# Output projections summed in two reserved PSUM banks, half of the channels at a time, with new orders inside two attentions

## The chip, the cores and the metric

One Trainium2 chip, 8 cores. Each core works on one batch element and talks to no other. The metric is the device time in microseconds (us) of the slowest core; lower is better.

## What is computed

A row block `x` of 256 x 256 (fp32) passes, for each batch element:

```python
# everything per batch element; H = 16 heads of 16 channels
h = layernorm(x)                                   # norm 0
ca = mha(h, ctx)         # first attention: 77 keys from the context
y = ln(ca @ co_w + co_b + h) * co_g + co_be        # norm 1
sa = mha(y, y)           # second attention: 256 keys of its own
y = ln(sa @ so_w + so_b + y) * so_g + so_be        # norm 2
y = ln(gelu(y @ fi_w + fi_b) @ fo_w + fo_b + y) * fo_g + fo_be   # norm 3
x = x + y
x = x + fp8_linear(layernorm(x))                   # norm 4
x = x + mha(layernorm(x), ctx) @ Wo + bo           # norm 5, third attention, masked, 77 keys
x = x + top2_of_8_experts(layernorm(x))            # norm 6
```

## The kernel before

Everything stays on the chip. The 256 rows are two tiles of 128 ("streams" s = 0, 1 in the norms); the 256 channels are two blocks of 128, eight heads each (also indexed by s in the attentions). PSUM has eight banks: a ring of three for each stream (`bank[s]`, `RING = 3`) and two others, `obank[0]` and `obank[1]`. A job on the ring takes bank `JOB_OF[ph] % 3` and first waits until the job three places before has been read (`free`, L1155). The obanks hold the values' projection, the transposed maxima (`obank[1]`), the weighted sums of each attention, and the second feed-forward product.

The order of all work is one list written by hand, `SCHEDULE` (L150). Each engine runs through that list and issues its own part of each phase, in that order. So a phase's place in the list is its place in each engine's queue. The phases of an attention come from `attention_phases` (L110):

- `mx` (TensorE L1319/L1322, VectorE L946/L948): scores with queries on partitions, and their maxima. `split` (GpSimd L547/L549) splits the maxima in a rounded and a rest part. `mt` (TensorE L1334) transposes one group of maxima into `obank[1]`, and ScalarE (L721) or VectorE (L952) copies it to `max_t`; `on_scalar` says which.
- `vproj` (TensorE L1181): the projection of the values into `obank[0]`, then two copies to `Vx` (ScalarE L670).
- `ex` (TensorE L1351 scores, L1359 minus the maximum; ScalarE L715): the scores with keys on partitions, and exp. `pv` (TensorE L1192): the weighted sums and the sums of weights, eight heads at a time (j = 0 in `obank[0]`, j = 1 in `obank[1]`).
- `o_t` copies a sum bank out (VectorE L960 for j = 0, ScalarE L729 for j = 1), `ot` transposes it (TensorE L1383) and VectorE divides (reciprocals L970, products L974, into `o_n`). `ao_t` transposes back (TensorE L1392); ScalarE (L737, channel block 0) and VectorE (L894, block 1) copy it to `ao`.
- `oproj`: TensorE puts the residual in by a product with the identity (L1406), and adds the output projection (L1181). Then comes the norm: `stats` (VectorE L834, L839), `rstd` (GpSimd L529), `norm` (VectorE L862), `z_t` (TensorE L1220).

`w8_setup` 0 to 2 are steps of VectorE that prepare the fp8 weights; they may stand anywhere ahead of `ffn8`. `KEEP_UP` (L245) counts products of constants (TensorE L1171, tile `busy`) put ahead of some phases, which compute nothing that is used.

The core of `oproj` before:

```python
for s in STREAMS:
    b = free(s, ph)
    ...
    mm(b[:, 0:D], ident, (R if a < 2 else X)[:, s, :], start=True, stop=False)
for s in STREAMS:
    if c.unread(s, ("ao_t", a)):
        eng.wait_ge(*c.reader(s, ("ao_t", a)))
for s in STREAMS:
    b = free(s, ph)
    fill(project(b[:, 0:D], lambda k: ao[:, k, tile(s)], lambda k: W(wo, k, 0, D), first=False), s, ph)
```

Of the kernel before, what the change touches and what calls it, by code (L numbers as in the profile page):

```python
# [19 lines left out]
P = 128  # L20
S, D = 256, 256
# [88 lines left out]
def attention_phases(a):  # L110
# [5 lines left out]
    values = [("vproj", a, s) for s in STREAMS] if a < 2 else []  # L116
# [29 lines left out]
def layernorm(n):  # L146
# [8 lines left out]
    + layernorm(2) + [("z_t", 2), ("ffn1", 0), ("mask_setup",), ("ffn1", 1), ("w8_setup", 2), ("ffn2",)]  # L155
# [9 lines left out]
def jobs_of(ph, s):  # L165

    name = ph[0]
    if name in ("z_t", "ao_t"):

        return ["act" if s == 0 else "dve"]  # L170
    if ph == ("oproj", 2):
        return ["dve" if s == 0 else "act"]
# [4 lines left out]
    return {  # L177
        "ctx": ["act"], "q": ["dve"], "k": ["dve"], "qk": ["dve"], "ks": ["act"], "mx": ["dve"],
        "ot": ["dve"], "oproj": ["dve"], "ffn1": ["act"], "z_fp8": ["dve"], "ffn8": ["act"],
        "router": ["dve"], "expert": ["dve"],  # L180
    }.get(name, [])
# [12 lines left out]
Z_COUNT = {0: 1, 3: 2, 4: 3, 5: 4, 6: 5}  # L194
# [24 lines left out]
def on_scalar(a, g):  # L219

    return g == 0 or a == 1 and g < 3
# [13 lines left out]
for _ph in SCHEDULE:  # L235
# [3 lines left out]
    for _s in STREAMS:  # L239
        for _e in jobs_of(_ph, _s):  # L240
# [5 lines left out]
    ('z_t', 0): (24, 0), ('q', 0): (4, 0), ('mx', 0, 0): (0, 1), ('mt', 0, 0): (2, 0), ('mt', 0, 3): (1, 0),  # L246
    ('ot', 0, 1): (2, 0),
    ('ao_t', 0): (4, 0), ('z_t', 1): (13, 0), ('k', 1): (8, 0), 
# [3 lines left out]
    ('ot', 2, 1): (3, 0), ('ao_t', 2): (5, 0), ('z_t', 6): (13, 0), ('router',): (1, 0),  # L252
# [4 lines left out]
           "fp16_ready", "feat_rounded", "feat_split", "gelu_split", "logits_ready", "expl_ready", "weights_ready",  # L257
# [38 lines left out]
def build(nc, x, ctx_in, mask0, mask1, mask1_t, weights, w8_t, cols, rows, router_t, router_b, b_experts,  # L296
          constants, out):
    ex = ExitStack()
    with ex:
# [199 lines left out]
        def _(eng):  # L499
# [21 lines left out]
            for ph in SCHEDULE:  # L521
# [48 lines left out]
                for s in STREAMS:  # L570
# [7 lines left out]
                    elif n in (1, 2):  # L578
# [3 lines left out]
                        if c.unread(s, ("oproj", ATT_OF_NORM[n])):  # L582
                            eng.wait_ge(*c.reader(s, ("oproj", ATT_OF_NORM[n])))
# [16 lines left out]
        def _(eng):  # L600
# [6 lines left out]
            for ph in SCHEDULE:  # L607
# [55 lines left out]
                elif name == "vproj" and ph[1] < 2:  # L663
                    a = ph[1]
                    kt = ATT[a]["kt"]
                    np_ = P if kt == 2 else NK
                    if ph[2] == 1:
                        eng.wait_ge(v_full, a + 1)
                        for s in STREAMS:
                            a_.activation(Vx[a][s][0:np_, 0:kt, :, 0:HD], obank[0][0:np_, s * S:s * S + kt * P].rearrange("p (t h d) -> p t h d", t=kt, d=HD),  # L670
                                          ACT.Copy).then_inc(v_copied, 1)
                elif name == "vproj":
# [46 lines left out]
                elif name == "mt" and on_scalar(*ph[1:]):  # L719
                    eng.wait_ge(max_turned, 4 * ph[1] + ph[2] + 1)  # L720
                    a_.activation(max_t[:, ph[2], :], obank[1][:, 0:S], ACT.Copy).then_inc(max_copied, 1)  # L721
# [44 lines left out]
                elif name == "ex_hi":  # L766

                    for s in STREAMS:
                        if c.news("o_full", s, 1):
                            eng.wait_ge(sems["o_full"][s], 1)  # L770
# [5 lines left out]
                elif name == "x_copy":  # L776
# [9 lines left out]
                    b = bank[s][JOB_OF["oproj", 2] % RING]  # L786
                    a_.activation(X[:, s, :], b[:, 0:D], ACT.Copy).then_inc(c.counted("act_read", s), 1)
# [11 lines left out]
        def _(eng):  # L799
# [5 lines left out]
            def source(n, s):  # L805

                if n in ATT_OF_NORM:
                    return bank[s][JOB_OF["oproj", ATT_OF_NORM[n]] % RING][:, 0:D]
                return obank[s][:, 0:D] if n == 3 else X[:, s, :]
# [9 lines left out]
            for ph in SCHEDULE:  # L819
                name = ph[0]  # L820
                if name == "stats":
                    for s in STREAMS:
                        if ph[1] == 0:
                            eng.wait_ge(x_in, 16)
                        elif ph[1] in ATT_OF_NORM:
                            job = JOB_OF["oproj", ATT_OF_NORM[ph[1]]]
                            if c.news("bank_full", s, job + 1):
                                eng.wait_ge(sems["bank_full"][s], job + 1)
                        elif ph[1] == 3:
                            if c.news("o_full", s, 1):  # L830
                                eng.wait_ge(sems["o_full"][s], 1)
# [21 lines left out]
                elif name == "norm":  # L853
                    n = ph[1]
                    for s in STREAMS:
# [5 lines left out]
                        else:  # L861
                            v.tensor_scalar(Z[:, s, :], source(n, s), mv[:, s, 0:1], rstd[:, s:s + 1], ALU.subtract, ALU.mult).then_inc(  # L862
                                c.counted("dve_read" if n in (1, 2) else "z_ready", s), 1)
# [86 lines left out]
                elif name == "mt" and not on_scalar(*ph[1:]):  # L950
                    eng.wait_ge(max_turned, 4 * ph[1] + ph[2] + 1)
                    v.tensor_copy(max_t[:, ph[2], :], obank[1][:, 0:S]).then_inc(max_copied, 1)  # L952
# [23 lines left out]
                elif name == "x_copy":  # L976

                    s = 0
                    b = bank[s][JOB_OF["oproj", 2] % RING]
                    v.tensor_copy(X[:, s, :], b[:, 0:D]).then_inc(c.counted("dve_read", s), 1)  # L980
# [14 lines left out]
                elif ph == ("w8_setup", 1):  # L995
                    setup(v.tensor_copy(small, f8))
                    setup(v.tensor_scalar(mag, raw8, FP8_MAX, -FP8_MAX, ALU.min, ALU.max))
# [3 lines left out]
                elif ph == ("w8_setup", 2):  # L1001
# [104 lines left out]
                elif name == "b_experts":  # L1106
                    for s in STREAMS:
                        eng.wait_ge(sems["bias_full"][s], 1)
                        eng.wait_ge(*c.own(s))
                        if c.unread(s, ("oproj", 2)):  # L1110
                            eng.wait_ge(*c.reader(s, ("oproj", 2)))
# [30 lines left out]
        def _(eng):  # L1142
# [55 lines left out]
            for ph in SCHEDULE:  # L1198
                name = ph[0]
                if name in ("ctx", "q", "k", "qk", "ks", "qs", "ex", "oproj", "ffn1", "expert"):  # L1200
# [6 lines left out]
                elif name in ("z_t", "z_fp8"):  # L1207
                    n = 4 if name == "z_fp8" else ph[1]
                    for s in STREAMS:
# [4 lines left out]
                        if n in (1, 2):  # L1214
                            if c.unread(s, ("oproj", ATT_OF_NORM[n])):
                                eng.wait_ge(*c.reader(s, ("oproj", ATT_OF_NORM[n])))
                        elif c.news("z_ready", s, Z_COUNT[n]):
# [20 lines left out]
                elif name == "vproj" and ph[1] < 2:  # L1238
                    a, s = ph[1:]
# [4 lines left out]
                    for t in range(at["kt"]):  # L1244
                        np_ = NK if at["ctx"] else P
                        left = (lambda k: ctx_t[:, k, 0:NK]) if at["ctx"] else (lambda k: feat[:, k, tile(t)])
                        last = project(obank[0][0:np_, s * S + t * P:s * S + (t + 1) * P], left, lambda k: W(at["w"] + "v", k, s * P, (s + 1) * P))
                    if s == 1:
# [46 lines left out]
                elif name == "mx":  # L1295
# [5 lines left out]
                    for s in STREAMS:  # L1301
                        keep_up(s, ph, free(s, ph))
                        if c.unread(s, ks):
# [273 lines left out]
```

## Time and profile before

| what | value |
|---|---|
| median of 3 runs | 136.57 us (136.56 to 136.57) |
| the profiled execution's own time | 136.56 us |
| its span, slowest core (core 1) | 134.7 us |
| spans of the 8 cores | 133.9 to 134.7 us |
| TensorE busy | 125.5 us (93%) |
| VectorE busy | 83.2 us (62%) |
| ScalarE busy | 61.8 us (46%) |

The span runs from the first to the last instruction of a core; 1.86 us of the execution's time lie around it. Line numbers are those of the kernel before. PE is TensorE, PEld its weight loads, DVE VectorE, ACT ScalarE, POOL GpSimd, SP the queue that issues most transfers. In the timeline, a row merges like instructions: its duration reaches from the first start to the last end, and a matmul's end lies later than the start of the next one, as matmuls are pipelined. An fp32 matmul has two records.

### The profile page before, as it was taken

To read this page: it belongs to the slowest core of one execution; us is meant where nothing else is said; L and a number is where in the kernel's file an instruction comes from. 1 tells how busy PE (TensorE), PEld (TensorE's weight loads), DVE (VectorE), ACT (ScalarE), POOL (GpSimd) and SP (SyncE) were. 2 spreads that over 40 slices of the span, in tenths; PEclk is the share of its full clock that TensorE was granted. 3 is DMA by queue.
4 is the path that set the end of the run, shared out by engine and by line. 5 is a ranking of instruction groups with operands and counts; after the bars stand their busy time and mean duration, and the time that the engine had idled before them with its cause. 6 is when DMAs were issued, how large, how long until landed. Compare 5 with 4: busy or idle time off the path is not lost.

```text
span 134.7 us, 2655 instructions; the slowest of 8 cores (133.9 to 134.7 us)
## 1 busy us (share of the span) xinstructions
PE 125.5 (93%) x998; PEld 103.6 (77%) x998; DVE 83.2 (62%) x250; ACT 61.8 (46%) x137; POOL 49.7 (37%) x93
## 2 busy tenths in 40 slices
PE   6987999999999999998999998899999999999990
PEld 6877986488898776646979997799787658887680
DVE  2426275356356985547584999763284386669872
ACT  4324537659377288753345804557414452050100
POOL 8600433605998551000380002426012699840000
PEclk9999999999999999999999999999999999999999
DMA  3999999830000008900000000000000000000002
GB/s 108 168 313 251 303 363 317 282 122 0 0 0 0 7 0 287 342 1 0 0 0 5 0 0 0 0 5 0 2 0 0 5 0 0 0 0 0 5 0 78
DMA packets 3920, 9.98 MB, mean 74 GB/s; under 512 B 1247, under 2 KB 2244, under 8 KB 3268
## 3 DMA queue, kind: packets, MB, share of 16 engines
q1 hardware_dynamic: 3764, 9.80, 23.0%
q8 instruction: 8, 0.13, 0.4%
q10 hardware_dynamic: 144, 0.02, 0.2%
q14 instruction: 4, 0.03, 0.1%
HBM read 9.55 MB, written 0.26 MB: 73 GB/s over the span
## 4 chain that ended last, share of the span: by engine, by line
PE 61%; DVE 24%; issue 4%; ACT 3%; POOL 3%; DMA 3%; DVEq 0%; POOLq 0%; ACTq 0%
PE ring L1181 11%; PE ring L1171 6%; PE obank L1192 5%; PE ring L1292 5%; PE ring L1287 4%; PE ring L1319 3%; PE ring L1351 3%; PE ring L1359 3%; DMA X<-in_x 3%; PE ring L1220 2%; PE obank L1181 2%; DVE stats L834 2%; PE obank L1334 2%; PE ring L1322 2%; PE ring L1406 2%
## 5 line engine op out<-in xcount | busy, mean ns | idle before, releaser
L1171 PE MATMUL ring<-busy 128*128 128x256 f32 x154 | 26.1, 316 | 1.8 <-POOL busy L502 1.1
L1171 PEld LDWEIGHTS ring<-busy 128*128 128x128 f32 x154 | 22.2, 212 | 3.0 <-POOL busy L502 1.1
L715 ACT ACTIVATE probs<-ring 77x512 f32<-77x512 f32 (+1 forms) x32 | 17.4, 593 | 6.8 <-PE ring L1359 6.5
L948 DVE TENSOR_REDUCE mxv<-ring 128x2 f32<-128x512 f32 x16 | 9.9, 684 | 1.9 <-PE ring L1322 1.9
L658 ACT ACTIVATE q_hi<-ring,col 128x256 fp32r<-128x256 f32 (+1 forms) x12 | 5.1, 426 | 11.8 <-PE ring L1181 11.5
L529 POOL TENSOR_TENSOR rstd<-mv,half_neg 128x1 f32<-128x1 f32 x6 | 3.3, 552 | 19.1 <-DVE mv L839 19.1
L547 POOL CAST mpad<-mxv 128x8 fp32r<-128x8 f32 x12 | 2.4, 197 | 21.3 <-DVE mxv L946 15.8
L566 POOL TENSOR_TENSOR w_lo<-w,w_hi 128x512 fp32r<-128x512 f32 x8 | 10.2, 1304 | 0.0
L921 DVE SCALAR_TENSOR_TENSOR q_lo<-ring,col,q_hi 128x256 fp32r<-128x256 f32 (+1 forms) x12 | 4.9, 418 | 7.9 <-ACT q_hi L658 7.7
L531 POOL TENSOR_TENSOR rstd<-mv,half_neg 128x2 f32<-128x2 f32 x4 | 2.8, 701 | 18.1 <-DVE mv L846 18.1
L946 DVE TENSOR_REDUCE mxv<-ring 128x4 f32<-128x308 f32 x16 | 6.8, 472 | 4.2 <-PE ring L1319 3.9
L1287 PE MATMUL ring<-q_hi,sel 128*128 128x256 f32 (+1 forms) x48 | 9.4, 292 | 0.0
L1292 PE MATMUL ring<-q_lo,sel 128*128 128x256 f32 (+1 forms) x48 | 9.1, 286 | 0.1
L1192 PE MATMUL obank<-probs,Vx 77*17 77x256 f32 (+1 forms) x128 | 8.3, 382 | 0.2 <-ACT probs L715 0.2
L1351 PE MATMUL ring<-Qs,Ks 64*77 64x256 f32 (+1 forms) x64 | 7.6, 315 | 0.2 <-DVE mxv L948 0.2
L1181 PE MATMUL ring<-feat,w 128*128 128x256 f32 x32 | 7.6, 386 | 0.2
L952 DVE CAST max_t<-obank 128x256 fp32r<-128x256 f32 x7 | 3.0, 424 | 7.6 <-PE obank L1334 7.6
L591 POOL TENSOR_TENSOR w_lo<-w,w_hi 128x512 fp32r<-128x512 f32 x6 | 7.5, 1287 | 0.0
L1287 PEld LDWEIGHTS ring<-q_hi,sel 128*128 128x128 f32 x48 | 7.2, 190 | 0.3
L1292 PEld LDWEIGHTS ring<-q_lo,sel 128*128 128x128 f32 x48 | 7.0, 189 | 0.5 <-DVE q_lo L921 0.5
L1359 PE MATMUL ring<-max_t,sel_max 64*77 64x256 f32 (+1 forms) x64 | 6.7, 285 | 0.4
L1181 PEld LDWEIGHTS ring<-feat,w 128*128 128x128 f32 x32 | 5.8, 190 | 1.3 <-issue 0.5
(215 smaller groups left out, 295.0 us busy)
## 6 DMA issues: line engine op xcount, KB each, us to landing
w<-in_weights SPq DMA_DIRECT2D x4, 1024.0 KB, 11.6
w<-in_weights SPq DMA_DIRECT2D x6, 256.0 KB, 8.5
w<-in_weights SPq DMA_DIRECT2D x2, 768.0 KB, 11.8
row<-in_rows SPq DMA_DIRECT2D x1, 1408.0 KB, 9.4
X<-in_x SPq DMA_DIRECT2D x1, 256.0 KB, 3.7
w_raw<-in_w_t SPq DMA_DIRECT2D x1, 256.0 KB
out<-X SPq DMA_DIRECT2D x2, 128.0 KB, 1.8
ctx_raw<-in_ctx SPq DMA_DIRECT2D x1, 77.0 KB
```

The source lines that it names most:

```text
L566: g.tensor_tensor(w_lo[:, split_cols(i)], w[:, split_cols(i, SPLIT_FIRST)], w_hi[:, split_cols(i)].bitcast(F32), ALU.subtract).then_inc(ex ...
L591: g.tensor_tensor(w_lo[:, split_cols(i)], w[:, split_cols(i, SPLIT_FIRST)], w_hi[:, split_cols(i)].bitcast(F32), ALU.subtract).then_inc(ff ...
L715: a_.activation(probs[s][0:np_, 2 * (gb % 2) + row_half(s, ph[3]), :], b[0:np_, :], ACT.Exp, scale=QSCALE).then_inc(c.counted("act_read", ...
L946: ins = v.tensor_reduce(mxv[:, gr, :, p, :], scores[:, :, :, 0:NK], AX.X, ALU.max)
L948: ins = v.tensor_reduce(mxv[:, gr, :, p, ph[2] // 2 % 2], b[:, :].rearrange("p (t k) -> p t k", t=TT), AX.X, ALU.max)
L1171: mm(b[:, 0:2 * P], busy[:, 0:P], busy[:, :], start=True, stop=True)
L1181: last = mm(o, left(k), right(k), start=first and k == 0, stop=end and k == n - 1)
L1192: last = mm(obank[j][32 * g:32 * g + HD + 1, s * S:(s + 1) * S], Vx[a][s][0:np_, t, 4 * j + g, :], src, start=t == 0 and s == 0, stop=t == ...
L1287: mm(b[:, j * wide:(j + 1) * wide], sel[:, 2 * key, hp, :], q_hi[s][:, int(key), 0:wide], start=first and j == 0, stop=True, skip_group_ch ...
L1292: last = mm(b[:, j * wide:(j + 1) * wide], sel[:, 2 * key + 1, hp, :], q_lo[s][:, int(key), 0:wide], start=False, stop=True, skip_group_ch ...
L1351: mm(b[0:np_, h * S:(h + 1) * S], Ks[a][s][rows, 2 * j + h, t * P:t * P + np_], Qs[s][rows, 2 * j + h, :], start=a != 2 and h == 0, stop=T ...
L1359: last = mm(b[0:np_, h * S:(h + 1) * S], sel_max[rows, h, 0:np_], max_t[rows, gr, :], start=False, stop=True, skip_group_check=True)
```

## The change

It has five parts.

1. **Output projections.** All three go to `obank[s]` and no longer to the ring. The residuals become phases `resid` of their own: that of s = 0 ahead of `ot` 1, that of s = 1 behind it. The projection goes by halves k of the channels: it waits for the copy of half 0 alone, adds it for both streams, then waits for half 1. The ring loses one job for each attention. `z_ready` takes the place of `dve_read` for norms 1 and 2, and `x_copied` is a new signal between the copies of x, the transposed weights (`w_t`) and the biases of the experts.
2. **Fillers.** In `KEEP_UP`, `ot` 1 goes from 2, 4 and 3 to 0, 1 and 0, `ao_t` from 4, 5 and 5 to 1, 2 and 2 (first, second and third attention), and the two ahead of the first attention's `mt` 0 go.
3. **First attention.** All four `mx` come ahead of the exps. The maxima are transposed two groups at a time (four products, then two copies by one engine: ScalarE for groups 0 and 1, VectorE for 2 and 3). VectorE copies the values.
4. **Second attention.** The values' projection comes in pieces of one stream and one tile, the second stream's pieces around exp (0, 0); its copies to `Vx` stand behind exp (1, 0); `mx` 5 comes ahead of exp (1, 0); `mt` 2 ahead of `mx` 7; `mt` 3 behind `pv` (1, 1); `ot` 0 ahead of `pv` 2. The VectorE steps `w8_setup` come in four pieces, and all but the last are done ahead of `ot` 0.
5. **Third attention.** The products that lay the mask's biases come ahead of the waits for queries and keys, in `mx`.

```diff
@@ attention_phases
+    values = [[("vproj", a, s, t) for t in range(ATT[a]["kt"])] for s in STREAMS] if a < 2 else [[], []]
+    copied = [("v_copy", a)] if a < 2 else []
-    if ctx:
-        scores = maxima(0) + split(0) + maxima(1) + split(1) + values + maxima(2) + split(2) + mt(0) + ex(0, 0) + mt(1) + maxima(3) + split(3)
-        scores += ex(0, 1) + mt(2) + ex(1, 0) + mt(3) + ([("b_split",)] if a == 2 else []) + ex(1, 1) + pv(0, 0, 1)
+    if a == 0:
+        scores = maxima(0) + split(0) + maxima(1) + split(1) + maxima(2) + split(2) + values[0] + maxima(3) + split(3) + values[1] + mt(1)
+        scores += ex(0, 0, 1) + copied + mt(3) + ex(1, 0, 1) + pv(0, 0, 1)
         scores += [("o_t", a, 0)] + pv(1, 0, 1) + [("ot", a, 0)]
@@
     else:
-        scores = maxima(1) + values[:1] + maxima(3) + split(1) + maxima(4) + mt(0) + ex(0, 0) + values[1:] + maxima(6) + split(2)
-        scores += mt(1) + ex(1, 0) + maxima(5) + ex(0, 1) + maxima(7) + split(3) + mt(2) + ex(1, 1) + pv(0, 0) + ex(2, 0) + pv(0, 1)
-        scores += pv(1, 0) + mt(3) + ex(3, 0) + [("w8_setup", 0)] + pv(1, 1) + [("o_t", a, 0)] + ex(2, 1) + ex(3, 1) + pv(2, 0, 1)
-        scores += [("ot", a, 0), ("w8_setup", 1)] + pv(3, 0, 1)
-    return stack + scores + [("o_t", a, 1), ("ot", a, 1), ("ao_t", a), ("oproj", a)]
+        scores = maxima(1) + values[0] + maxima(3) + split(1) + maxima(4) + mt(0) + values[1][:1] + ex(0, 0) + values[1][1:] + maxima(6) + split(2)
+        scores += mt(1) + maxima(5) + ex(1, 0) + copied + ex(0, 1) + mt(2) + maxima(7) + split(3) + [("w8_setup", 0)] + ex(1, 1)
+        scores += pv(0, 0) + ex(2, 0) + pv(0, 1) + pv(1, 0) + ex(3, 0) + pv(1, 1) + mt(3) + [("w8_setup", 1), ("o_t", a, 0), ("w8_setup", 2)]
+        scores += ex(2, 1) + ex(3, 1) + [("ot", a, 0)] + pv(2, 0, 1) + pv(3, 0, 1)
+    return stack + scores + [("o_t", a, 1), ("resid", a, 0), ("ot", a, 1), ("resid", a, 1), ("ao_t", a), ("oproj", a)]
@@ helpers
 def on_scalar(a, g):
-    return g == 0 or a == 1 and g < 3
+    return g < (2, 3, 1)[a]
+def turned_with(a, g):
+    return (g - 1, g) if a == 0 else (g,)
@@ VectorE
+                elif ph == ("v_copy", 0):
+                    eng.wait_ge(v_full, 1)
+                    for s in STREAMS:
+                        v.tensor_copy(Vx[0][s][0:NK, 0, :, 0:HD], obank[0][0:NK, s * S:s * S + P].rearrange("p (h d) -> p h d", d=HD)).then_inc(v_copied, 1)
@@ TensorE, mt
+                    for i, gr in enumerate(new):
+                        for t in range(TT):
+                            last = mm(obank[1][:, tile(2 * i + t)], mpad[:, gr, t, :], ident_r[:, :], start=True, stop=True)
@@ TensorE, resid and oproj
+                elif name == "resid":
+                    a, s = ph[1:]
...
+                    for t in STREAMS:
+                        if c.news(f"o_read_{s}", t, a + 1):
+                            eng.wait_ge(sems[f"o_read_{s}"][t], a + 1)
+                    mm(obank[s][:, 0:D], ident, (R if a < 2 else X)[:, s, :], start=True, stop=False, skip_group_check=True)
                 elif name == "oproj":
...
+                    for k in range(KC):
+                        if c.unread(k, ("ao_t", a)):
+                            eng.wait_ge(*c.reader(k, ("ao_t", a)))
+                        for s in STREAMS:
+                            last = mm(obank[s][:, 0:D], ao[:, k, tile(s)], W(wo, k, 0, D), start=False, stop=k == KC - 1, skip_group_check=True)
```

## Rows read from the trace of the kernel before

**Rows 1.** The page: its first line, its busy times, the granted clock in 40 slices.

```profile
span 134.7 us, 2655 instructions; the slowest of 8 cores (133.9 to 134.7 us)
...
PE 125.5 (93%) x998; PEld 103.6 (77%) x998; DVE 83.2 (62%) x250; ACT 61.8 (46%) x137; POOL 49.7 (37%) x93
...
PEclk9999999999999999999999999999999999999999
```

**Rows 2.** The timeline, first attention: start us, us, what [idle before].

```profile
17.28 1.10 PE L1181 MATMUL obank<-w,ctx_t 128*77 128x128 f32 x8
...
18.31 0.64 PE L1319 MATMUL ring<-Ks,Qs 64*128 64x78 f32 x8
...
19.59 0.39 ACT L721 ACTIVATE max_t<-obank 128x256 fp32r<-128x256 f32 x1 [0.74 <-PE obank L1334]
...
20.52 1.08 ACT L715 ACTIVATE probs<-ring 77x512 f32<-77x512 f32 x2 [0.55 <-PE ring L1359]
...
24.67 1.92 PE L1192 MATMUL obank<-probs,Vx 77*17 77x256 f32 x32
...
24.77 1.08 ACT L715 ACTIVATE probs<-ring 77x512 f32<-77x512 f32 x2 [0.39 <-PE ring L1359]
```

**Rows 3.** The timeline, first attention's end and its output projection.

```profile
26.93 0.48 PE L1171 MATMUL ring<-busy 128*128 128x256 f32 x2
...
27.25 0.61 PE L1383 MATMUL ring<-const,o_t 128*128 128x128 f32 x4
...
28.32 0.66 PE L1392 MATMUL ring<-const,o_n 128*128 128x128 f32 x4
...
28.80 0.47 ACT L737 ACTIVATE ao<-ring,col 128x256 f32<-128x256 f32 x1 [1.43 <-PE ring L1392]
...
28.82 1.03 PE L1406 MATMUL ring<-R,const 128*128 128x256 f32 x4
...
29.02 0.48 DVE L894 TENSOR_SCALAR ao<-ring,col 128x256 f32<-128x256 f32 x1 [0.56 <-PE ring L1392]
...
29.68 1.93 PE L1181 MATMUL ring<-w,ao 128*128 128x256 f32 x8
...
30.79 0.43 DVE L834 BATCH_NORM_STATS2 stats<-ring 128x6 f32<-128x256 f32 x1 [1.28 <-PE ring L1181]
...
31.27 0.19 DVE L839 BATCH_NORM_AGGREGATE mv<-stats 128x2 f32<-128x9 f32 x1
...
31.66 0.43 DVE L834 BATCH_NORM_STATS2 stats<-ring 128x6 f32<-128x256 f32 x1 [0.20 <-PE ring L1181]
```

**Rows 4.** The timeline, second attention, its scores and weighted sums.

```profile
48.13 0.66 ACT L670 ACTIVATE Vx<-obank 128x256 f32<-128x256 f32 x2
...
49.60 2.22 ACT L715 ACTIVATE probs<-ring 128x512 f32<-128x512 f32 x4 [0.28 <-PE ring L1359]
...
54.99 0.42 DVE L952 CAST max_t<-obank 128x256 fp32r<-128x256 f32 x1 [2.36 <-PE obank L1334]
...
55.66 3.29 ACT L715 ACTIVATE probs<-ring 128x512 f32<-128x512 f32 x6 [0.78 <-PE ring L1359]
...
56.35 0.75 DVE L960 COPY o_t<-obank 128x256 f32<-128x256 f32 x2
...
57.54 1.11 PE L1192 MATMUL obank<-probs,Vx 128*17 128x256 f32 x16 [0.21 <-ACT probs L715]
...
59.17 1.06 PE L1192 MATMUL obank<-probs,Vx 128*17 128x256 f32 x16
```

**Rows 5.** The timeline, second attention's end.

```profile
60.79 0.71 PE L1383 MATMUL ring<-const,o_t 128*128 128x128 f32 x4
...
61.59 0.43 DVE L1000 CAST w_large<-w_f 128x512 f32<-128x512 fp8e4 x1
...
62.05 0.28 DVE L970 RECIPROCAL recip<-ring 128x8 f32<-128x8 f32 x2
...
62.64 0.66 PE L1392 MATMUL ring<-const,o_n 128*128 128x128 f32 x4 [0.55 <-DVE o_n L974]
```

More of the change, by code:

```diff
@@ L978, in _ @@
                     s = 0
-                    b = bank[s][JOB_OF["oproj", 2] % RING]
-                    v.tensor_copy(X[:, s, :], b[:, 0:D]).then_inc(c.counted("dve_read", s), 1)
+                    v.tensor_copy(X[:, s, :], obank[s][:, 0:D]).then_inc(c.counted("x_copied", s), 1)
                 elif name == "mask_setup":
@@ L1243, in _ @@
                         eng.wait_ge(obank_zero, 2)
[L1244 to L1248, printed above, removed]
+                    np_ = NK if at["ctx"] else P
+                    left = (lambda k: ctx_t[:, k, 0:NK]) if at["ctx"] else (lambda k: feat[:, k, tile(t)])
+                    last = project(obank[0][0:np_, s * S + t * P:s * S + (t + 1) * P], left, lambda k: W(at["w"] + "v", k, s * P, (s + 1) * P))
+                    if s == 1 and t == at["kt"] - 1:
                         last.then_inc(v_full, 1)
@@ L1302, in _ @@
                         keep_up(s, ph, free(s, ph))
+                    if a == 2:
+                        for s in STREAMS:
+                            mm(free(s, ph)[:, 0:2 * TT * NKP], ident_r[:, :], bias_qk[:, :, :].unsqueeze(2).to_broadcast([P, TT, 2, NKP]),
+                               start=True, stop=True, skip_group_check=True)
+                    for s in STREAMS:
                         if c.unread(s, ks):
@@ L1306, in _ @@
                             eng.wait_ge(*c.reader(s, ("qs", a, i)))
-                    if a == 2:
-                        for s in STREAMS:
-                            mm(free(s, ph)[:, 0:2 * TT * NKP], ident_r[:, :], bias_qk[:, :, :].unsqueeze(2).to_broadcast([P, TT, 2, NKP]),
-                               start=True, stop=True, skip_group_check=True)
                     for q in range(TT):
@@ L1331, in _ @@
                     keep_up(0, ph, obank[1])
-                    eng.wait_ge(max_split, n + 1)
-                    for t in range(TT):
-                        last = mm(obank[1][:, tile(t)], mpad[:, ph[2], t, :], ident_r[:, :], start=True, stop=True)
-                    last.then_inc(max_turned, 1)
+                    eng.wait_ge(max_split, n + len(new))
+                    for i, gr in enumerate(new):
+                        for t in range(TT):
+                            last = mm(obank[1][:, tile(2 * i + t)], mpad[:, gr, t, :], ident_r[:, :], start=True, stop=True)
+                    last.then_inc(max_turned, len(new))
                 elif name == "ex":
@@ L1397, in _ @@
                     weights_of(wo)
-                    for s in STREAMS:
-                        b = free(s, ph)
-                        if a < 2:
-                            if c.news("resid_ready", s, a + 1):
-                                eng.wait_ge(sems["resid_ready"][s], a + 1)
-                        elif c.news("x_biased", s, 3):
-                            eng.wait_ge(sems["x_biased"][s], 3)
-                        mm(b[:, 0:D], ident, (R if a < 2 else X)[:, s, :], start=True, stop=False)
-                    for s in STREAMS:
-                        if c.unread(s, ("ao_t", a)):
-                            eng.wait_ge(*c.reader(s, ("ao_t", a)))
-                    for s in STREAMS:
-                        b = free(s, ph)
-                        fill(project(b[:, 0:D], lambda k: ao[:, k, tile(s)], lambda k: W(wo, k, 0, D), first=False), s, ph)
+                    for k in range(KC):
+                        if c.unread(k, ("ao_t", a)):
+                            eng.wait_ge(*c.reader(k, ("ao_t", a)))
+                        for s in STREAMS:
+                            last = mm(obank[s][:, 0:D], ao[:, k, tile(s)], W(wo, k, 0, D), start=False, stop=k == KC - 1, skip_group_check=True)
+                            if k == KC - 1:
+                                last.then_inc(c.counted("o_full", s), 1)
                 elif name == "ffn1":
```

98 lines of the change are left out of this document (48 added, 50 removed), and 2 rows, old and new, of the table KEEP_UP.

## The prediction

> **What bounds the kernel now.** I read the page first, then the chain that ended last, then the timeline of each stretch that the diff touches. The page shows TensorE busy for 93% of the span at its full clock, 2.4 GHz, in every slice [rows 1]. That share misleads: some of it is fillers, products of constants. So what counts is not TensorE's work but the waits that the fillers cover, and those I read from the timeline. The reader is to see two kinds. In the first attention every exp comes after a transposed maximum: the idle times ahead of ScalarE's exps (0.55 and 0.39 us for the first and the last pair [rows 2]) are waits for that loop of four engines. At each attention's end is a chain without any parallel work: copy, transpose, divide, transpose back, copy, project, statistics [rows 3, 5].
>
> The profiled execution took 136.56 us, 0.01 under the median of 136.57; its span is 134.7, with 1.86 us around it [rows 1]. The sum is made against 136.56.
>
> **Output projections (three times).** Before, the two residual products start at 28.82, right behind the transposes back, and the projection starts at 29.68 [rows 3]. The copies it needs end at 29.27 (ScalarE) and 29.50 (VectorE) [rows 3]. So the projection waits for the residuals and not for the copies: they cost 29.68 - 28.82 = 0.86 us, 0.43 each. After, half 0 can start at the end of ScalarE's copy plus about 0.08 for the signal: 29.35 on the old times, 1.03 behind the start of `ao_t`. Each product of the projection takes about 0.43 to 0.44 (four in 1.93, which ends with a drain of some 0.17) [rows 3]. By halves, stream 0 is full after three products, stream 1 after four: 29.35 + 3 x 0.44 + 0.15 = 30.82, and 31.26. Before, stream 1 was full at 29.68 + 1.93 = 31.61 and stream 0 two products of 0.44 earlier, at 30.73, just ahead of the two statistics at 30.79 and 31.66 [rows 3]. So stream 0 is 0.1 later and stream 1 0.35 earlier. But VectorE takes them one behind the other: statistics, then the aggregate from 31.27 to 31.46, then the next statistics [rows 3], at least 0.70 per stream. Stream 1's statistics can't start before 30.79 + 0.10 + 0.70 = 31.59, and before they started at 31.66. Of 0.35 us, 0.07 is left, and this is the term: -0.07 in each attention. Bounds: 0 (stream 0's delay decides) to -0.35 (it doesn't, for stream 0's chain runs ahead on GpSimd).
>
> **Residuals in place of fillers.** In the first attention `resid` 0 (0.43) stands where two fillers took 27.25 - 26.93 = 0.32 [rows 3]. The transposes that end the chain start 0.11 later, and VectorE's divide follows them. `resid` 1 and one filler take some 0.55 to 0.6 behind those transposes, and four fillers took about the same there; the divide ends at nearly the same time, so `ao_t` is late by 0.11 in all (bounds 0 and 0.3). In the third attention three fillers are replaced by 0.43, a tie, and behind them five by one residual and two fillers, a tie within 0.05. With -0.07 the third attention gives 0, first attention +0.04 from these two parts. The waits for `x_copied`, the new signal, come several us behind the copies; nothing is queued behind them that they could hold.
>
> **First attention, pairs.** On TensorE, the stretch from 17.28 on gets: `mx` 2, half the values, `mx` 3, the other half, then four transposing products where two stood. Before, the first copy of a maximum started at 19.59 [rows 2]. It is now later by one `mx` (0.64 with its drain, about 0.5 back to back [rows 2]) and two more products (0.2), and earlier by two fillers (0.32, as at the end [rows 3]): +0.4 to +0.5, so at about 20.05. From copy to first exp it is 20.52 - 19.59 = 0.93 [rows 2]: the first exp at 20.98, 0.46 late. Then the four pairs of exps: before they lie at 20.52 to 25.85 in 5.33 us, although four pairs of 1.08 are 4.3 us; the rest is idle [rows 2]. After, groups 0 and 1 are both there before the second pair; only between the second and the third pair may a gap of some 0.3 stay, for the second turning and VectorE's copy. The last exp ends at 20.98 + 4.3 + 0.3, less the overlap of neighbours (0.1 each), so near 25.3 to 25.4, and 0.45 earlier than before. The weighted sums ran 24.67 to 26.59 with TensorE never idle in them [rows 2]; they now start 0.8 earlier, and wait for the last exp, not the other way. That adds 0.1. Term: -0.55 (bounds: +0.5 if all gaps stay and the late start is paid in full, -1.0 if ScalarE runs with no gap at all). VectorE's two copies of values take the idle time ahead of the second turning, so they cost nothing; without that cover they would cost up to 0.66, by ScalarE's row for the wider pair [rows 4].
>
> First attention: -0.55 + 0.11 - 0.07, about -0.5.
>
> **Second attention.** Its end first. The last transposes of `ot` start at 60.79, but VectorE's reciprocals start at 62.05 and `ao_t` at 62.64, after 0.55 of idle TensorE [rows 5]. What held them is the last of five `w8_setup` steps, at 61.59 [rows 5], each step 0.46 from the next (62.05 - 61.59). In the first attention the same path is 28.32 - 27.25 = 1.07 long [rows 3]; here 62.64 - 60.79 = 1.85 [rows 5]. ScalarE's second copy sets the second half of these transposes (0.71 in place of 0.61), so allow 0.2 more: 1.27. The five steps now stand around `o_t` 0, in time in which VectorE had nothing: its copies there run 56.35 to 57.10 [rows 4], and `ot` 0 comes only behind `pv` 2, which ends at 58.65. Gain: 1.85 - 1.27 = 0.58.
>
> What goes against it lies further up. ScalarE's exp (0, 0) now stands behind a piece of values on TensorE (half of the 1.10 us that eight such records take [rows 2]), so it is some 0.35 late; the copies to `Vx` (0.66 [rows 4]) now come between exp (1, 0) and exp (0, 1). Before, these exps ran 49.60 to 51.82 without a gap [rows 4], so exp (0, 1) is 0.66 later. But ScalarE was idle 0.78 ahead of 55.66 [rows 4], and exp (3, 0) no longer stands behind `mt` 3, so the lateness is gone by then. New is that `mt` 3 comes behind `pv` (1, 1): its copy (0.42 at 54.99 before [rows 4]) ends near 56.3, and exp (2, 1) needs it. That lands exp (2, 1) near 56.8, as before (the second of three pairs in 3.29 from 55.66 [rows 4]). Next, `ot` 0 is put ahead of `pv` 2. Its input is ready after `mt` 3's copy, one `w8_setup` step (0.46) and the two copies (0.75 [rows 4]): 57.5, where `pv` 2 started at 57.54 before [rows 4]. From there TensorE has the same three pieces in another order, and ends them at about 60.2, as before. Term: 0 (bounds -0.5, if `ot` 0 finds its data early and only the last exp binds; +0.7, if the 0.66 isn't made good). With the projection: -0.58 - 0.07, rounded to -0.6.
>
> **Mask products in the third attention.** They cost nothing and give nothing: the timeline has no TensorE idle ahead of them, for the queries are copied long before. `resid`, signals and ring: one job fewer leaves every wait for a free bank where it was or earlier, but `mx` 7 of the second attention, which now waits until `mx` 5 is read; VectorE reduces these in a row anyway, and that is some 0.1 us, inside the bounds above.
>
> Sum: -0.5 - 0.6 + 0 = -1.1, so 136.56 - 1.1 = **135.5 us**.
>
> **Rivals.**
>
> 1. *Second attention gives back its gain*: the late exps and the late `mt` 3 push the last `pv` by about 0.6, which cancels the 0.58. For it: three things now stand ahead of exp (2, 1) on three engines. Against: 0.78 idle. Time: 136.56 - 0.5 = 136.1.
> 2. *The loops close better than I sum*: ScalarE gapless in the first attention (-1.0) and `pv` 3 bound by the last exp (-0.2 more). Time: 134.9.
> 3. *The pairs don't close the gaps*: ScalarE waits as before, so the late first exp stays (+0.46 and +0.04), and only the second attention gains. Time: 136.4 to 136.5, no change.
> 4. *Slower, by ScalarE's order in both attentions*: rival 3, and the 0.66 of values' copies stays as well: +0.5 + 0.66 - 0.6, at 137.1. It decides from the point at which the last exp of the second attention ends over 0.6 us later, measured from that attention's start. Against it speaks the same idle time.
> 5. *The clock falls*: a new idle of about 0.5 us stands between `ao_t` and the projection, with fewer fillers around it. Before, TensorE was idle for 0.55 us ahead of `ao_t` in the second attention [rows 5], and the clock stayed full [rows 1], which speaks against it. If it fell to 1.2 GHz for just the projection, 1.93 us would become 3.9 [rows 3]: +1.9 once, 137.4. The Trainium skill ("TensorE: Matmul & The Clock Gate", "A second HAM failure mode: psum-queue depth-cycling") says that short idle times between groups of products can make the clock swing between its levels. By that rule the time would be this rival's; the trace before does not agree so far, with its 0.55 us idle at full clock.
>
> **How the numbers follow.** Chances: forecast 0.48, rival 1 0.20, rival 2 0.08, rival 3 0.10, rival 4 0.10, rival 5 0.04. A measurement of this kernel tells 0.2% (0.27 us) from no change. Faster: 0.48 + 0.20 + 0.08 = 0.76; same 0.10; slower 0.14. The range goes from 134.6 (rival 2 with a projection's bound of -0.35 in one attention) to 136.7 (rival 3 with 0.2 for its bound), which leaves out rivals 4 and 5. The forecast's own range is 135.1 to 135.9.
>
> **What would show it.** Right: VectorE's reciprocals of the second attention's end start within 0.5 us of the transposes, and `ao_t` follows at 1.3 us; the exps of the first attention start 0.4 later and end 0.4 earlier, nearly joined; the projection starts 1.0 behind `ao_t`, and stream 1's statistics follow stream 0's aggregate at once, with no wait for TensorE. Wrong: ScalarE idle before several exps of the first attention; the last `pv` of the second later against the start of its scores; a granted clock under 1.0; or stream 1's norm early by the full 0.35.

## The result and the profile after

The changed kernel takes 134.56 us (median of 4 runs, 134.52 to 135.41), the kernel before 136.57 beside it. The ratio is 0.9858, 95% interval 0.9836 to 0.9880: 1.4% or 2.0 us less. The forecast was 135.5, right in direction, with a little over half of the gain (1.1 of 2.0 us); the time lies 0.04 us under the low end of its range. The profiled execution took 134.59 us, with a span of 132.8. Some executions of some kernels here run with one or more cores at a lower clock and take up to 152 us; each ratio leaves these out, a median with its extremes does not, and the rows of e3 come from core 0, which kept its clock.

The page after, its first line, busy times and granted clock, against [rows 1]: the same share of TensorE, the same full clock, 19 TensorE instructions fewer.

```profile
span 132.8 us, 2620 instructions; the slowest of 8 cores (132.0 to 132.8 us)
...
PE 123.2 (93%) x979; PEld 101.6 (76%) x979; DVE 82.4 (62%) x251; ACT 60.7 (46%) x136; POOL 50.6 (38%) x93
...
PEclk9999999999999999999999999999999999999999
```

To find where the 2.0 us come from, I compare intervals between the same landmarks, since all later starts shift.

| stretch | before, us | after, us | difference | forecast |
|---|---|---|---|---|
| first scores to first transpose of the sums, first attention | 10.25 | 9.49 | -0.76 | -0.55 |
| from there to `ao_t` | 1.80 | 1.98 | +0.18 | +0.11 |
| `ao_t` to the second attention's first projection | 6.62 | 6.49 | -0.13 | -0.07 |
| second attention, first scores to last weighted sum | 18.80 | 18.37 | -0.43 | 0 |
| from there to `ao_t` | 2.41 | 1.79 | -0.62 | -0.58 |
| `ao_t` to the first feed-forward product | 6.62 | 6.43 | -0.19 | -0.07 |
| third attention, `pv` to `ao_t` | 3.93 | 4.05 | +0.12 | 0 |
| third attention, `ao_t` to the aggregate of stream 1 | 3.81 | 3.63 | -0.18 | -0.07 |

The differences add up to -2.01 us, so the whole gain lies in these stretches.

The first attention's timeline after, against [rows 2]. ScalarE's eight exps are one merged row of 4.20 us, without a gap, where before each pair waited 0.27 to 0.55 us. They start 0.44 later and end at 25.16 in place of 25.85.

```profile
20.96 4.20 ACT L721 ACTIVATE probs<-ring 77x512 f32<-77x512 f32 x8 [0.27 <-PE ring L1363]
...
25.77 0.66 PE L1387 MATMUL ring<-const,o_t 128*128 128x128 f32 x4
```

Its output projection, against [rows 3]. The projection (L1418) starts 1.10 us behind `ao_t` in place of 1.36, after 0.44 us in which it waits for ScalarE's copy of half 0. Stream 0's statistics come 2.67 behind `ao_t` (2.47 before); stream 1's follow at 31.00, right behind the aggregate and without a wait for TensorE, 3.25 behind `ao_t` (3.34 before). Its aggregate, which closes the statistics, comes at 31.43, 3.68 behind `ao_t` (3.81 before).

```profile
27.75 0.66 PE L1396 MATMUL ring<-const,o_n 128*128 128x128 f32 x4
...
28.23 0.47 ACT L744 ACTIVATE ao<-ring,col 128x256 f32<-128x256 f32 x1 [1.61 <-PE ring L1396]
...
28.85 1.96 PE L1418 MATMUL obank<-w,ao 128*128 128x256 f32 x8 [0.44 <-ACT ao L744]
...
30.42 0.43 DVE L834 BATCH_NORM_STATS2 stats<-obank 128x6 f32<-128x256 f32 x1 [1.49 <-PE obank L1418]
...
30.89 0.19 DVE L839 BATCH_NORM_AGGREGATE mv<-stats 128x2 f32<-128x9 f32 x1
...
31.00 0.39 DVE L834 BATCH_NORM_STATS2 stats<-obank 128x6 f32<-128x256 f32 x1
```

The second attention, against [rows 4, 5]. Its first scores are the landmark for all times in it; in the kernel before they start at 41.43:

```profile
41.43 0.74 PE L1322 MATMUL ring<-Ks,Qs 64*128 64x256 f32 x8
```

After, they start at 40.73, so 0.70 is added to a time below to set it beside one of before. `mt` 3's copy at 55.14 holds TensorE for 0.15 us (55.62) and ScalarE for 0.77; `ot` 0 runs at 56.52 with no wait, and all 32 products of `pv` 2 and 3 follow in one piece. The reciprocals come 0.45 behind the last transposes, not 1.26.

```profile
40.73 0.74 PE L1324 MATMUL ring<-Ks,Qs 64*128 64x256 f32 x8
...
50.38 1.12 ACT L721 ACTIVATE probs<-ring 128x512 f32<-128x512 f32 x2
...
55.14 0.42 DVE L953 CAST max_t<-obank 128x256 fp32r<-128x256 f32 x1 [2.30 <-PE obank L1338]
...
55.48 0.42 DVE L1001 CAST w_small<-w_f 128x512 f32<-128x512 fp8e4 x1
...
55.62 0.50 PE L1363 MATMUL ring<-max_t,sel_max 64*128 64x256 f32 x4 [0.15 <-DVE max_t L953]
...
55.94 0.76 DVE L966 COPY o_t<-obank 128x256 f32<-128x256 f32 x2
...
56.16 2.06 ACT L721 ACTIVATE probs<-ring 128x512 f32<-128x512 f32 x4 [0.77 <-PE ring L1363]
...
56.52 0.73 PE L1387 MATMUL ring<-const,o_t 128*128 128x128 f32 x4
...
57.18 1.92 PE L1198 MATMUL obank<-probs,Vx 128*17 128x256 f32 x32
...
59.69 0.69 PE L1387 MATMUL ring<-const,o_t 128*128 128x128 f32 x4
...
60.14 0.48 DVE L976 RECIPROCAL recip<-ring 128x8 f32<-128x8 f32 x2 [0.97 <-PE ring L1387]
...
60.89 0.60 PE L1396 MATMUL ring<-const,o_n 128*128 128x128 f32 x4
```

### The profile page after: what moved, and what is told of

It reads as the page before. It is cut to its first block, busy times and chain, and to the rows that moved or that the text cites. A ratio compares the mean times of both kernels' runs of the same rounds, so it can differ in the third digit from the quotient of the medians.

```text
span 132.8 us, 2620 instructions; the slowest of 8 cores (132.0 to 132.8 us)
## 1 busy us (share of the span) xinstructions
PE 123.2 (93%) x979; PEld 101.6 (76%) x979; DVE 82.4 (62%) x251; ACT 60.7 (46%) x136; POOL 50.6 (38%) x93
## 4 chain that ended last, share of the span: by engine, by line
PE 54%; DVE 22%; POOL 11%; ACT 4%; issue 4%; DMA 3%; DVEq 0%; POOLq 0%
POOL w_lo L575 8%; PE ring L1187 7%; PE ring L1177 5%; PE ring L1294 5%; PE ring L1289 4%; PE obank L1198 4%; PE ring L1321 3%; DVE Z L862 3%; DMA X<-in_x 3%; PE obank L1187 3%; PE ring L1363 2%; PE ring L1223 2%; PE obank L1418 2%; PE ring L1355 2%; PE ring L1324 2%
## 5 line engine op out<-in xcount | busy, mean ns | idle before, releaser
L1177 PE MATMUL ring<-busy 128*128 128x256 f32 x137 | 24.0, 322 | 1.8 <-POOL busy L511 1.1
L1177 PEld LDWEIGHTS ring<-busy 128*128 128x128 f32 x137 | 20.2, 214 | 2.7 <-POOL busy L511 1.1
L1418 PE MATMUL obank<-w,ao 128*128 128x256 f32 x24 | 5.9, 388 | 1.3 <-ACT ao L744 1.3
```

The source lines that it names most:

```text
L1177: mm(b[:, 0:2 * P], busy[:, 0:P], busy[:, :], start=True, stop=True)
L1418: last = mm(obank[s][:, 0:D], ao[:, k, tile(s)], W(wo, k, 0, D), start=False, stop=k == KC - 1, skip_group_check=True)
```

## The experiments

All kernels ran beside the kernel before, and each ratio is against those executions of it. "The stretch of the sums" is the time from the second attention's first scores to the end of its last weighted sum, in the profile: 18.80 us before, 18.37 after.

### e3: the first attention's order undone

```diff
-        scores = ... maxima(2) + split(2) + values[0] + maxima(3) + split(3) + values[1] + mt(1)
-        scores += ex(0, 0, 1) + copied + mt(3) + ex(1, 0, 1) + pv(0, 0, 1)
+        scores = ... values[0] + values[1] + copied + maxima(2) + split(2) + mt(0) + ex(0, 0) + mt(1) + maxima(3) + split(3)
+        scores += ex(0, 1) + mt(2) + ex(1, 0) + mt(3) + ex(1, 1) + pv(0, 0, 1)
-    return (g - 1, g) if a == 0 else (g,)
+    return (g,)
+    ('mt', 0, 0): (2, 0)    # KEEP_UP; and the values copied by ScalarE, group 1 of the maxima by VectorE
```

> The changed kernel with the first attention's scores in the old order: one group of maxima turned at a time, values ahead of the third scores, copied by ScalarE, two fillers ahead of the first turning. Theory A: the pairs took the idle time out of ScalarE's exps, 0.75 us by the two profiles: 135.2 to 135.4 us, and ScalarE again idle 0.3 to 0.5 us ahead of each pair of exps. Rival B (the first attention's gain is from its output projection): under 0.3 us slower.

Measured: ratio 0.9906 (0.9891 to 0.9920), some 0.65 us above the changed kernel by the ratios (136.57 x 0.0048) and 0.88 by the medians. ScalarE on core 0, exps only:

```profile
20.11 1.08 ACT L727 ACTIVATE probs<-ring 77x512 f32<-77x512 f32 x2 [0.54 <-PE ring L1364]
...
24.36 1.08 ACT L727 ACTIVATE probs<-ring 77x512 f32<-77x512 f32 x2 [0.39 <-PE ring L1364]
```

The idle times of before are back (0.54 ahead of the first pair and 0.39 ahead of the last). Theory A holds: from the first scores to the first transpose this kernel takes 10.25 us, as before the change, and so 0.76 more than the changed one. Which of the four moves (pairs of maxima, values later, copies on VectorE, two fillers less) gives how much was not separated.

### e4: the projections alone

```diff
# kept: projections in the sum banks, residual phases, fewer fillers at ot 1 and ao_t, the mask's products
# both attentions and the w8_setup steps in the old order; of the second attention:
+        scores = maxima(1) + values[0] + maxima(3) + split(1) + maxima(4) + mt(0) + ex(0, 0) + values[1] + copied + maxima(6) + split(2)
+        scores += mt(1) + ex(1, 0) + maxima(5) + ex(0, 1) + maxima(7) + split(3) + [] + mt(2) + ex(1, 1) + pv(0, 0) + ex(2, 0) + pv(0, 1)
```

> The kernel before with nothing but the output projections changed (sum banks, halves, residuals in the waits, fewer fillers) and the mask products ahead of the waits; both attentions in the old order. Theory A: -0.13 us for each projection, less 0.18 and 0.07 us for residuals that take longer than the fillers did: 136.2 to 136.5 us. Rival B: the 0.9 us that the forecast missed is here, three times 0.3: about 135.6 us.

Measured: ratio 0.9996 (0.9988 to 1.0005): no difference. The part that the change is named after gives nothing by itself, so theory B is out. The mask's products ran only in this company. In its profile VectorE's reciprocals still stand behind the last step of `w8_setup`, 1.24 us behind the transposes, so what the new residuals cost or save in that attention is hidden behind the steps; this run can't show it.

```profile
60.69 0.70 PE L1388 MATMUL ring<-const,o_t 128*128 128x128 f32 x4
...
61.47 0.43 DVE L1007 CAST w_large<-w_f 128x512 f32<-128x512 fp8e4 x1
...
61.93 0.28 DVE L977 RECIPROCAL recip<-ring 128x8 f32<-128x8 f32 x2
```

### e5 and e2: the fp8 steps alone, and the fp8 steps undone

```diff
# in the kernel before
-        ... ex(3, 0) + [("w8_setup", 0)] + pv(1, 1) + [("o_t", a, 0)] + ... + [("ot", a, 0), ("w8_setup", 1)] + pv(3, 0, 1)
+        ... + split(3) + [("w8_setup", 0)] + ... + pv(1, 1) + [("w8_setup", 1), ("o_t", a, 0), ("w8_setup", 2)] + ... + [("ot", a, 0)] + pv(3, 0, 1)
```

> The kernel before with only the preparing steps of the fp8 weights moved to where the change has them (first pair ahead of the last scores' exps, one ahead of the first copy of sums, four behind it). Theory A: they were all that held the last divide, so the reciprocals start 0.4 us behind the last transposes and the time is 0.55 to 0.6 us less, 136.0 us. Rival B: the step ahead of the copy of sums delays something else, or the transposes' other input is late: under 0.3 us.

Measured: median 135.99, the kernel before beside it 136.70; ratio 0.9940 (0.9899 to 0.9981), so 0.3 to 1.4 us less. That is too wide to size the term; the profile does it. The reciprocals come 0.47 us behind the transposes, `ao_t` 1.16, and from the last weighted sum to `ao_t` it takes 1.73 us in place of 2.41, 0.68 less:

```profile
61.97 0.71 PE L1384 MATMUL ring<-const,o_t 128*128 128x128 f32 x4
...
62.44 0.48 DVE L970 RECIPROCAL recip<-ring 128x8 f32<-128x8 f32 x2 [1.41 <-PE ring L1384]
...
63.13 0.66 PE L1393 MATMUL ring<-const,o_n 128*128 128x128 f32 x4
```

The forecast's term of 0.58 has the right cause and is a little small for this edit. The undoing in the changed kernel (`w8_setup` 0, two steps, ahead of `o_t` 0; `w8_setup` 1 and 2, five steps, behind `ot` 0) shows something else:

> The changed kernel with the preparing steps of the fp8 weights (w8_setup) back where they were, one pair ahead of the first copy of sums and five behind the first divide. Theory A: they hold VectorE's last divide of the second attention again, by about 0.6 us or more (the sums now end earlier against VectorE, so up to 1.2): 135.2 to 135.8 us, reciprocals over 1 us behind the last transposes. Rival B: the steps were off the path, and the 0.6 us came from the reordered exps: within 0.2 us of 134.56.

Measured: ratio 0.9882 (0.9869 to 0.9894), +0.33 by the ratios and +0.45 by the medians. Its interval touches that of the changed kernel, and the time lies between what theories A and B say; the profile says where it goes.

```profile
55.91 0.43 DVE L999 CAST w_f<-w_mag 128x512 fp8e4<-128x512 f32 x1
...
56.38 0.75 DVE L966 COPY o_t<-obank 128x256 f32<-128x256 f32 x2
...
56.95 0.74 PE L1387 MATMUL ring<-const,o_t 128*128 128x128 f32 x4 [0.38 <-DVE o_t L966]
...
60.04 0.43 DVE L1006 CAST w_large<-w_f 128x512 f32<-128x512 fp8e4 x1
...
60.12 0.70 PE L1387 MATMUL ring<-const,o_t 128*128 128x128 f32 x4
...
60.65 0.41 DVE L976 RECIPROCAL recip<-ring 128x8 f32<-128x8 f32 x2 [0.18 <-PE ring L1387]
```

The last step starts at 60.04 and the reciprocals at 60.65, 0.53 behind the transposes: it hardly holds them. `ot` 0 is so early here (56.95) that all five steps fit in behind it. From the last weighted sum to `ao_t` it takes 1.79 us, as in the changed kernel. The cost is ahead of that: two steps in place of one stand before the copies of sums, `ot` 0 now waits 0.38 us for the copy, and the stretch of the sums is 18.75 us, 0.38 more. So two parts of the change each free the last divide, and either would do.

### e6, e7, e9: the second attention's order undone, one move back, one move alone

```diff
# e6: the scores in the old order, steps at their new places.  e7: only ot 0 back behind pv 2.
# e9: e6, but
-        ... ex(2, 1) + ex(3, 1) + pv(2, 0, 1) + [("ot", a, 0)] + pv(3, 0, 1)
+        ... ex(2, 1) + ex(3, 1) + [("ot", a, 0)] + pv(2, 0, 1) + pv(3, 0, 1)
```

> The changed kernel with the second attention's scores in the old order (values whole, copied ahead of exp (1, 0), mt 2 behind mx 7, mt 3 ahead of exp (3, 0), ot 0 behind pv 2), the preparing steps left at their new places. Theory A: the second attention lost 0.43 us from its first scores to its last weighted sum by order alone: 134.95 to 135.05 us, and pv (0, 0) is 10.9 us behind the first scores in place of 10.4. Rival B: the order gives nothing and only the steps count: 134.6.

> The changed kernel with ot 0 of the second attention behind pv 2 again and nothing else. Theory A: TensorE then waits about 0.1 to 0.3 us ahead of pv 2 for the exp (2, 1), a wait that ot 0 now fills, and ends the sums that much later: 134.7 to 134.85 us. With the steps already done the divide isn't held. Rival B: the last exp sets the end either way: 134.56.

> The kernel of e6 (second attention's scores in the old order, steps at their new places) with one difference: ot 0 ahead of pv 2. Theory A: e6 and e7 end their sums at the same place, so the new order of the scores alone gives nothing; what gives is ot 0 in TensorE's wait for exp (2, 1). Then this run ends its sums 0.3 to 0.4 us earlier than e6 and is as fast as the changed kernel within 0.1 us: 134.6 to 134.7. Rival B: it takes both, as ScalarE's exps are 0.1 us later in the old order: half of it, about 134.85.

Measured: e6 135.09 (ratio 0.9883, 0.9843 to 0.9924), e7 135.07 (0.9869, 0.9834 to 0.9904), e9 134.67 (0.9858, 0.9837 to 0.9879). The intervals overlap, so the place is read from TensorE's timeline. First e6, then e7 (its first scores start at 40.70), then e9:

```profile
40.68 0.74 PE L1324 MATMUL ring<-Ks,Qs 64*128 64x256 f32 x8
...
56.78 1.11 PE L1198 MATMUL obank<-probs,Vx 128*17 128x256 f32 x16 [0.21 <-ACT probs L721]
...
57.83 0.66 PE L1387 MATMUL ring<-const,o_t 128*128 128x128 f32 x4
...
58.41 1.06 PE L1198 MATMUL obank<-probs,Vx 128*17 128x256 f32 x16
```

```profile
56.76 1.12 PE L1198 MATMUL obank<-probs,Vx 128*17 128x256 f32 x16 [0.21 <-ACT probs L721]
...
58.39 1.06 PE L1198 MATMUL obank<-probs,Vx 128*17 128x256 f32 x16
```

```profile
41.05 0.74 PE L1324 MATMUL ring<-Ks,Qs 64*128 64x256 f32 x8
...
56.87 0.66 PE L1387 MATMUL ring<-const,o_t 128*128 128x128 f32 x4
...
57.46 1.92 PE L1198 MATMUL obank<-probs,Vx 128*17 128x256 f32 x32
```

With `ot` 0 behind `pv` 2, TensorE waits 0.21 us for an exp ahead of `pv` 2, and the stretch of the sums is 18.79 us in the old order (e6) and 18.75 in the new (e7). With `ot` 0 in front it is 18.33 in the old order (e9) and 18.37 in the new (the changed kernel). So this one move is worth 0.46 us in the old order and 0.38 in the new. Theory A of e9 holds, e6's time is 0.04 above its theory A, and e7's 0.2 above its own (134.7 to 134.85). Pieces of values, later copies, `mx` 5, `mt` 2 and `mt` 3 together add nothing that can be seen: e9, with none of them, is as fast as the changed kernel. What they gain early (`pv` (0, 0) is 0.44 earlier after the first scores) is lost at exp (2, 1), which waits for the copy of `mt` 3.

### e10: the fillers put back

```diff
-    ('ot', 0, 1): (0, 0), ('ao_t', 0): (1, 0), ('ot', 1, 1): (1, 0), ('ao_t', 1): (2, 0), ('ot', 2, 1): (0, 0), ('ao_t', 2): (2, 0)
+    ('ot', 0, 1): (2, 0), ('ao_t', 0): (4, 0), ('ot', 1, 1): (4, 0), ('ao_t', 1): (5, 0), ('ot', 2, 1): (3, 0), ('ao_t', 2): (5, 0)
```

> The changed kernel with all fillers that the change took from ot 1 and ao_t put back. Theory A: the fillers now stand between the residuals and the transposes and delay those: ot 1 by about 0.25 to 0.4 us, ao_t by up to 0.35 us, three times: 135.3 to 136.2 us, the clock full as before. Rival B: the clock is what suffers from fewer fillers, and with them the time is no worse: 134.56.

Measured: ratio 0.9997 (0.9975 to 1.0018), 1.9 us above the changed kernel: all of its gain, and more than theory A gave it (136.2 at most). The third attention's end shows it:

```profile
110.28 0.60 PE L1409 MATMUL obank<-X,const 128*128 128x256 f32 x2
...
110.52 0.70 PE L1177 MATMUL ring<-busy 128*128 128x256 f32 x3
...
111.75 0.95 PE L1177 MATMUL ring<-busy 128*128 128x256 f32 x5
...
112.53 0.60 PE L1396 MATMUL ring<-const,o_n 128*128 128x128 f32 x4
```

From the first transposes to `ao_t` it takes 2.69 us (109.84 to 112.53), in the changed kernel 1.97 (108.80 to 110.77). In the first attention the same stretch is 0.53 longer (2.51), and in the second the one from the last weighted sum 0.62 (2.41): 1.87 us with the third's 0.72. Fillers and residuals together are longer than the waits they stand in. The granted clock is full in both (0.998 to 1.000 on each core here), so fewer fillers cost nothing in clock.

### e11 and e1: the projection's order

```diff
# e11 waits for both halves, then goes stream by stream.  e1:
-                    for k in range(KC):
-                        if c.unread(k, ("ao_t", a)): eng.wait_ge(*c.reader(k, ("ao_t", a)))
-                        for s in STREAMS:
+                    for s in STREAMS:
+                        for k in range(KC):
+                            if c.unread(k, ("ao_t", a)): eng.wait_ge(*c.reader(k, ("ao_t", a)))
                             last = mm(obank[s][:, 0:D], ao[:, k, tile(s)], W(wo, k, 0, D), ...)
```

> The changed kernel with the projection waiting for both halves and going stream by stream, as before the change, but in the sum banks with the residuals already in. Theory A: it starts 0.23 us later behind ao_t (1.33 in place of 1.10), stream 0 is full 0.2 us earlier than in the changed kernel and stream 1 0.2 later, so VectorE's statistics of stream 1 come 0.1 to 0.2 us later: 134.7 to 134.9 us. Rival B: the waits by halves are worth the 0.35 us each of stream 1's projection: 135.3 or more.

> The changed kernel, but the projection takes stream 0 whole and then stream 1: half 0 of stream 0, wait for half 1, half 1 of stream 0, then both halves of stream 1. Theory A (VectorE's two statistics in a row set the norm, not TensorE): half 1 is copied 0.2 us after half 0, so nothing waits longer; stream 0 is full 0.44 us earlier, its statistics start that much earlier, and stream 1's start as soon as it is full, 0.1 to 0.15 us earlier than now, three times: 0.3 to 0.4 us faster than the changed kernel, about 134.2 us. Rival B (taking the halves for both streams in turn is what the change gains by): no faster than the changed kernel's 134.56, or up to 0.2 us slower for each projection.

Measured: e11 0.9870 (0.9846 to 0.9895), e1 0.9837 (0.9823 to 0.9851), the change 0.9858. Both intervals overlap the changed kernel's, so neither is settled by time. The statistics of e11, then of e1, first attention:

```profile
29.98 1.97 PE L1419 MATMUL obank<-w,ao 128*128 128x256 f32 x8 [0.67 <-DVE ao L894]
...
31.98 0.43 DVE L834 BATCH_NORM_STATS2 stats<-obank 128x6 f32<-128x256 f32 x1 [0.20 <-PE obank L1419]
```

```profile
28.87 1.97 PE L1418 MATMUL obank<-w,ao 128*128 128x256 f32 x8 [0.44 <-ACT ao L744]
...
30.01 0.43 DVE L834 BATCH_NORM_STATS2 stats<-obank 128x6 f32<-128x256 f32 x1 [1.05 <-PE obank L1418]
...
30.87 0.43 DVE L834 BATCH_NORM_STATS2 stats<-obank 128x6 f32<-128x256 f32 x1 [0.20 <-PE obank L1418]
```

Behind `ao_t` (28.65 and 27.78) stream 1's statistics start at 3.33 and 3.09, against 3.25 in the changed kernel. So by this profile the halves are worth 0.08 us for each projection, and stream by stream without the full wait is worth another 0.16: stream 0's statistics then start 2.23 behind `ao_t` and not 2.67, and VectorE is done with them when stream 1 is full.

### e8: two orders together, the fastest

```diff
+        ... ex(3, 0) + mt(3) + pv(1, 1) + [("w8_setup", 1), ...     # and the projection as in e1
```

> The changed kernel with two more changes: the projection stream by stream (as in e1) and mt 3 of the second attention ahead of pv (1, 1). Theory A: exp (2, 1) waits for the copy of mt 3 (TensorE idle 0.15, ScalarE idle 0.77 us); with it 0.56 us earlier on TensorE, the last two pairs of exps come 0.3 to 0.4 us earlier, and the sums follow: with e1's 0.1 us about 134.1 us. Rival B: VectorE's steps and copies of sums, or TensorE itself, are next and keep the end: 134.45, as e1.

Measured: 133.91 us (133.59 to 134.19), ratio 0.9786 (0.9751 to 0.9821), faster than the kernel before and the changed one, and a little more than theory A gave it (134.1).

```profile
54.90 2.64 ACT L721 ACTIVATE probs<-ring 128x512 f32<-128x512 f32 x5 [0.42 <-PE obank L1198]
...
55.85 0.66 PE L1387 MATMUL ring<-const,o_t 128*128 128x128 f32 x4
...
56.44 2.15 PE L1198 MATMUL obank<-probs,Vx 128*17 128x256 f32 x32
```

ScalarE's last exps form one row from 54.90, with 0.42 of idle in place of 0.77. Against the second attention's first scores (40.48 here) `ot` 0 starts 0.42 us earlier, the last exp ends 0.43 earlier and the stretch of the sums is 18.11 us, 0.26 less. The first attention's projection brings 0.12 ahead of it: from the first scores of the first attention to those of the second it takes 24.33 us in place of 24.45.

## Why the prediction was right in direction and short in size

**What held.** The steps of `w8_setup` held the last divide: forecast 0.58, in the profiles 0.68 alone (e5) and 0.62 in the changed kernel. The first exp of the first attention was forecast at 20.98 and came at 20.96. The clock stayed full, rival 5 is out. The Trainium skill's rule beside it ("TensorE: Matmul & The Clock Gate", "A second HAM failure mode: psum-queue depth-cycling"), that short idle times between groups of products can make the clock swing, did not show: three new waits of 0.44 us and full clock. Of the projection, the forecast said that VectorE's two statistics in a row eat the 0.35 us; the row at 31.00 behind the aggregate shows that, and the part alone gives nothing (e4). The projection starts 1.10 behind `ao_t` and not 1.03: from the end of ScalarE's copy to it there are 0.15 us, where I had allowed 0.08 for the signal.

**What failed.** The term 0 for the second attention's scores is the step that failed: it was -0.43. I had seen that `ot` 0 would no longer interrupt the sums, and kept the sum at 0 because I let `ot` 0 start only when both copies of sums were written, at 57.5, where `pv` 2 had started at 57.54. On the times of before (0.70 added), `mt` 3's copy ended at 56.26, as forecast, but `ot` 0 started at 57.22 and the sums ended at 59.80 in place of 60.23. I had added full durations of instructions one behind the other: copy 0.42, step 0.46, copies 0.75, together 1.63 us. In the rows after, the copy starts at 55.14, the step at 55.48, the copies at 55.94 and `ot` 0 at 56.52: 0.34, 0.46 and 0.58 from start to start, 1.38 us. `ot` 0 doesn't wait for the end of the second copy, at 56.70; e2, where it does wait for the copies, has it start 0.57 behind their start and 0.18 ahead of their end. So the start gives 0.32 us (57.22 for 57.54), and the other 0.11 comes from the three pieces themselves, which take 2.58 us in place of 2.69 with the sums uncut. By e6 against e9 and e7 against the changed kernel, the move of `ot` 0 is worth 0.46 and 0.38 us of the stretch. The bound of -0.5 that I had written beside the term was nearly reached.

**What was mis-sized.** First attention: -0.76 for -0.55. I left a gap of 0.3 us between the second and third pair of exps; there is none. Eight exps take 4.20 us in place of 5.33, which less the late start of 0.44 lets the last one end 0.69 earlier, not 0.45. That was the first half of rival 2, to which I gave 0.08; its price of -1.0 was too high. The copies to `Vx` cost exp (0, 1) 0.52 us and not 0.66 (they start at 49.86, the exp at 50.38): start to start again, not the duration. Each projection gave 0.13 to 0.19 from `ao_t` on, not 0.07. The aggregate of stream 1 shows it: it comes 0.13, 0.18 and 0.18 us earlier behind `ao_t` in the three attentions, and in the first one 0.09 of that is the earlier start of the statistics, the rest their distance to the aggregate (0.43 for 0.47). The residual ahead of `ot` 1 cost 0.18 and 0.12, not 0.11 and 0. The forecast also rounded twice in one direction: its own terms for the first two attentions add up to -1.16, not -1.1.

The undoings and single edits add up, within their noise: first attention 0.65 to 0.88 (e3), steps 0.68 (e5's profile), `ot` 0 0.34 to 0.46 (e9 against e6), projections 0 (e4), in all 1.7 to 2.0 of 2.0 us. What is left, up to 0.3 us, no run here separates from noise.

## What to carry to other kernels

Where work is issued in a fixed order and several engines take turns, price a queue by start-to-start distances from the trace and not by durations, and check which half of a double copy the next instruction waits for. Look for an instruction whose input is long ready and put it into the wait of a neighbour: that one move of `ot` 0 was worth 0.4 to 0.5 us. And when a residual product fills a wait, take the filler out that stood there: both together cost more than the wait.

## What was not expected of the hardware

Nineteen fewer products of constants left the granted clock at full (0.996 to 1.000 on each core), and putting 17 of them back (e10) cost 1.9 us with the clock unchanged; in these stretches the fillers bought no clock. It also surprised me how much a few of them cost: eight ahead of `ot` 1 and nine ahead of `ao_t`, 0.11 us each, since every stretch they stand in has hardly any wait left to hide them.
